# Ranks counted tile by tile in the node pass, second-slot comparisons on ScalarE, final rows in other memory

### What is the reference?

```python
xn = _layernorm(x)
x = x + gnn(xn, edge_index, edge_type, ...) + mix(xn, ...)
# ffn on x2 = _layernorm(x):
weights = (einsum('bsd,do->bso', x2, wr) + br)[..., 0]
k = int(0.5 * s)                      # 1562 of 3125
_, idx = top_k(weights, k)
sel_idx = idx[:, :k - 1]              # the 1561 largest; of equal weights, the lower row first
sel = take_along_axis(x2, sel_idx[:, :, None], axis=1)
y = gelu(sel @ w1 + b1) @ w2 + b2
y = y * take_along_axis(weights, sel_idx, axis=1)[..., None]
processed = zeros_like(x2).at[batch_idx, sel_idx].set(y)
return x + (processed + x2)
```

### What does the change do?

The rank of a row (how many rows stand ahead of it) is counted in the node pass. When the weights of tile r are known, TensorE turns the column into a row that is the same on every partition (into bank 5, which the second half of the FFN's first product uses too), ScalarE copies it beside the accumulator, and VectorE compares it with the tile's weights: against all earlier tiles in three pieces, and against the tile itself in two operations. The eight rounds at the end go. From group 62 on, the one-hot tile of a group's second slot is made on ScalarE as Relu(1 - 8 (key - row)^2), two passes, up to four groups ahead. Final rows lie in memory that the FFN's weights don't occupy, so that they can be made and stored while the last FFN tiles run; 16 tiles are made by VectorE and 9 by GpSimd, in seven stores.

```diff
-        finals = node_w[:, 0:C * TILES].rearrange("p (t n) -> p t n", t=TILES)
...
+        ahead = work[:, 258:258 + 63 * TILES].bitcast(f16).rearrange("p (t n) -> p t n", t=TILES)
+        rank_sums = work[:, 1850:1850 + 4 * TILES].rearrange("p (t k) -> p t k", k=4)
+        ties = work[:, 1960:1960 + 3 * RANK_W]
+        squares = [work[:, 4092 + WIN * k:4092 + WIN * (k + 1)] for k in range(2)]
+        tile_first, rank_totals, ranks = (work[:, 2280 + 32 * k:2280 + 32 * k + TILES] for k in range(3))
+        chosen_w = work[:, 2380:2380 + TILES]
...
+        def row_of(t):
+
+            return planes[:TOK, 0:3, t * TOK + 64:t * TOK + 64 + RANK_W]
+
+        def rows_before(t, k):
+            return planes[:TOK, k, 0:N].rearrange("p (t n) -> p t n", n=TOK)[:, 0:t, 64:64 + RANK_W]
+
+        def in_threes(ap):
+            return ap.rearrange("p (k n) -> p k n", n=RANK_W)
+
+        def final(t):
+
+            if t < 10:
+                return node_w[:, 4096 + C * t:4096 + C * (t + 1)]
+            if t < 22:
+                return rows[:, t - 10, :].bitcast(f32)
+            return work[:, 2512 + C * (t - 22):2512 + C * (t - 21)]
...
+        shared_from = EARLY + 2
+
+        by_vector = [0, 1, 2, 3, 4, 10, 11, 12, 13, 18, 19, 20, 21, 22, 23, 24]
+        by_pool = [5, 6, 7, 8, 9, 14, 15, 16, 17]
+        stores = ((0, 5), (5, 10), (10, 14), (14, 18), (18, 22), (22, 24), (24, 25))
...
-            for c, made in ((0, 5), (3, 5), (1, 10), (4, 10), (2, 15)):
-                sp.wait_ge(added if c >= 3 else chosen, made)
+            for first, end in stores:
+                done, mine = (chosen, by_vector) if first in by_vector else (added, by_pool)
+                sp.wait_ge(done, mine.index(end - 1) + 1)
                 for lo, hi in ((0, 112), (112, TOK)):
-                    sp.dma_start(out[c * 5 * TOK:(c + 1) * 5 * TOK, :].rearrange("(t p) n -> p t n", p=TOK)[lo:hi],
-                                 finals[lo:hi, c * 5:(c + 1) * 5, :]).then_inc(final_stored, 16)
-            sp.wait_ge(final_stored, 16 * 10)
+                    sp.dma_start(out[first * TOK:end * TOK, :].rearrange("(t p) n -> p t n", p=TOK)[lo:hi],
+                                 final_tiles(first, end)[lo:hi]).then_inc(final_stored, 16)
+            sp.wait_ge(final_stored, 16 * 2 * len(stores))
...
-            pool.wait_ge(base2_done, TILES)
-            for k, i in enumerate(range(DVE_TILES, TILES)):
+
+            pool.wait_ge(n_rows_in, TILES * 32)
+            pool.iota(tile_first.bitcast(i32), pattern=[[TOK, TILES]], base=0, channel_multiplier=0).then_inc(firsts_made, 1)
+            pool.wait_ge(weights_chosen, 1)
+            for k, i in enumerate(by_pool):
                 pool.wait_ge(y_weighed, k + 1)
                 t = Tile(None, i)
-                pool.tensor_tensor(finals[:TOK, i, :].rearrange("p (r n) -> p r n", r=RELS), kept(t, 0), kept(t, 1),
+                pool.tensor_tensor(final(i)[:TOK].rearrange("p (r n) -> p r n", r=RELS), kept(t, 0), kept(t, 1),
                                    ALU.add).then_inc(added, 1)
...
+            def keep_row(r):
+                act.wait_ge(row_turned, r + 1)
+                act.activation(row_of(r), in_threes(bank[5][:TOK, 0:3 * RANK_W]), ACT.Copy).then_inc(row_kept, 1)
+
+            def second_hots(first, end):
+
+                for g in range(max(first, shared_from), min(end, GROUPS)):
+                    n = g - shared_from
+                    wait_past(act, second_hot, n - 1)
+                    act.activation(squares[n % 2], keyrow[:, :], ACT.Square, bias=key_t[:, 1, g:g + 1], scale=-1.0)\
+                       .then_inc(hot_squared, 1)
+                    act.wait_ge(group_summed, g * 2 + 2)
+                    act.wait_ge(hot_squared, n + 1)
+                    act.activation(onehot[:, slot_of(g, 1), :], squares[n % 2], ACT.Relu, bias=onesf[:, 0:1], scale=-8.0)\
+                       .then_inc(second_hot, 1)
...
                 s, r, f = t - 1, t - 2, ffn_tile(t)
+                groups = [g + HOTS_AHEAD for g in node_groups(t)]
+                if t == 0:
+                    act.wait_ge(rows_cleared, 1)
+                    second_hots(shared_from, EARLY + HOTS_AHEAD)
+                if groups:
+                    second_hots(groups[0], groups[2])
                 if 0 <= s:
                     act.wait_ge(own_done, s + 1)
                     wait_past(act, gate_done, s)
...
                     act.activation(ta[:TOK, :], u[:TOK, C:C + 1], ACT.Tanh, scale=0.5, bias=gate[:TOK, :])\
                        .then_inc(tanh_done, 1)
+                if groups:
+                    second_hots(groups[2], groups[4])
+                if 0 <= r:
+                    keep_row(r)
                 if f is not None:
                     gelu(f, 0)
                     gelu(f, 1)
+                if groups:
+                    second_hots(groups[4], groups[-1] + 1)
...
             take_turned(TILES - 1)
-            for f in range(ffn_before(TILES + 1), TILES):
-                gelu(f, 0)
-                gelu(f, 1)
-                keep(f)
-
-            act.wait_ge(weights_chosen, 1)
-            act.wait_ge(y_kept, TILES)
-            for i in range(DVE_TILES, TILES):
-                y = kept(Tile(None, i), 0)
-                act.activation(y, y, ACT.Copy, scale=work[:TOK, i:i + 1]).then_inc(y_weighed, 1)
+            keep_row(TILES - 1)
+
+            def weigh_rows(first, end):
+                if first == 0:
+                    act.wait_ge(weights_chosen, 1)
+                    act.wait_ge(y_kept, by_pool[-1] + 1)
+                for i in by_pool[first:end]:
+                    y = kept(Tile(None, i), 0)
+                    act.activation(y, y, ACT.Copy, scale=chosen_w[:TOK, i:i + 1]).then_inc(y_weighed, 1)
+
+            first = ffn_before(TILES + 1)
+            assert first == TILES - 3
+            gelu(first, 0)
+            gelu(first, 1)
+            weigh_rows(0, 2)
+            keep(first)
+            weigh_rows(2, 5)
+            gelu(first + 1, 0)
+            weigh_rows(5, 7)
+            gelu(first + 1, 1)
+            weigh_rows(7, 9)
+            keep(first + 1)
+            gelu(first + 2, 0)
+            gelu(first + 2, 1)
+            keep(first + 2)
...
-                for k in range(2):
+                for k in range(2 if g < shared_from else 1):
...
-                dve.tensor_copy(w_all[:TOK, span(t.i, 1)], wcol[:TOK, :])
+                dve.tensor_scalar(w_all[:TOK, span(t.i, 1)], wcol[:TOK, :], br_rep[:TOK, :], None, ALU.add)\
+                   .then_inc(weight_done, 1)
...
+            def rank_earlier(r, k):
+
+                dve.wait_ge(weight_done, r + 1)
+                wait_past(dve, row_kept, r)
+                wait_past(dve, rank_link, 4 * r)
+                third = ahead[:TOK, 0:r, RANK_W * k:RANK_W * (k + 1)]
+                dve.scalar_tensor_tensor(third, rows_before(r, k), w_all[:TOK, r:r + 1], third, ALU.is_lt, ALU.add,
+                                         accum_out=rank_sums[:TOK, r, k:k + 1]).then_inc(rank_link, 1)
+
+            def rank_own(r):
+
+                dve.wait_ge(row_kept, r + 1)
+                dve.scalar_tensor_tensor(in_threes(ties[:TOK, :]), row_of(r), w_all[:TOK, r:r + 1],
+                                         in_threes(tri[:TOK, 0:3 * RANK_W]), ALU.is_equal, ALU.mult).then_inc(ties_made, 1)
+                dve.wait_ge(ties_made, r + 1)
+                dve.scalar_tensor_tensor(in_threes(ahead[:TOK, r, :]), row_of(r), w_all[:TOK, r:r + 1],
+                                         in_threes(ties[:TOK, :]), ALU.is_lt, ALU.add,
+                                         accum_out=rank_sums[:TOK, r, 3:4]).then_inc(rank_link, 1)
...
                 group(0)
+                earlier(0)
                 if s.exists():
                     invert_counts(s)
                 group(1)
                 if s.exists():
                     combine(s, 0, node)
                 group(2)
+                earlier(1)
                 if s.exists():
                     combine(s, 1, node)
                     weigh(s, node)
-                for q in range(3, 6):
-                    group(q)
+                group(3)
+                earlier(2)
+                group(4)
+                if r >= 0:
+                    rank_own(r)
+                group(5)
...
-            dve.wait_ge(base2_done, TILES)
+            last = TILES - 1
+            for k in range(3):
+                rank_earlier(last, k)
             pick = Links(dve, select_link)
             T, S = TOK, TILES
-
-            def field(at, n):
-                return work[:T, at:at + n]
-
-            w, sign, hi_i, lo_i, hi, lo = (field(32 * k, S) for k in range(6))
-            pick(dve.tensor_scalar(w, w_all[:T, :], br_rep[:T, :], None, ALU.add))
...
+            dve.wait_ge(rank_link, 4 * last + 3)
+            dve.wait_ge(firsts_made, 1)
+            dve.tensor_copy(ranks[:T], tile_first[:T].bitcast(i32))
```

(144 more changed lines are left out.)

### What does the profiler show before the change?

One profiled execution on the slowest core, in us unless ns is written; L12 is line 12 of the kernel. 1 busy time (PEld: TensorE's weight loads), 2 busy tenths in 40 slices (PEclk: granted clock), 3 DMA queues, 4 the chain that ended last, 5 costly groups with the idle time before them and its releaser, 6 DMA issues.

```text
span 610.7 us, 14491 instructions
## 1 busy us (share of the span) xinstructions
PE 536.6 (88%) x4515; PEld 463.4 (76%) x4516; DVE 475.5 (78%) x1893; ACT 255.0 (42%) x694; POOL 412.2 (67%) x443
## 2 busy tenths in 40 slices
PE   2428998979999879999999899999997999999960
PEld 1425665658998768999999789999996999998850
DVE  6984887886567498888777888888889788788765
ACT  2963543325776524344434333333332444443331
POOL 6646777776777777777777777777777777750004
PEclk9668999997999999999999999999998999999995
DMA  9546678784555644444444444444444444440006
GB/s 240 141 135 183 177 203 260 212 253 126 155 156 164 187 135 128 131 129 131 132 132 133 132 129 138 141 134 132 133 130 130 133 131 132 132 116 17 2 1 210
DMA packets 58777, 87.30 MB, mean 143 GB/s; under 512 B 13310, under 2 KB 45581, under 8 KB 58702
## 3 DMA queue, kind: packets, MB, share of 16 engines
q0 software_dynamic: 18816, 51.41, 29.9%
q1 hardware_dynamic: 38864, 33.38, 18.4%
q10 hardware_dynamic: 1022, 1.59, 0.9%
HBM read 70.33 MB, written 16.00 MB: 141 GB/s over the span
## 4 chain that ended last, share of the span: by engine, by line
PE 73%; DVE 14%; ACT 4%; issue 3%; DMA 2%; DVEq 1%; POOL 1%; SPq 0%
PE bank L1541 14%; PE bank L1554 13%; PE bank L1522 13%; PE bank L1326 9%; PE bank L1390 5%; PE bank L1512 3%; PE bank L1474 3%; PE bank L1464 3%; PE bank L1304 2%; PE bank L1330 2%; PE bank L1398 2%; DVE node_w L1291 2%; ACT acc L602 1%; DVE acc L959 1%; DMA acc<-in_x 1%
## 5 line engine op out<-in xcount | busy, mean ns | idle before, releaser
L527 POOL DMA_INDIRECT rows<-table,src_t x392 | 376.7, 961 | 131.6 <-issue 103.0
L1326 PEld LDWEIGHTS bank<-onehot,rows 128*128 128x128 f16 x1568 | 87.0, 99 | 40.0 <-issue 30.7
L1326 PE MATMUL bank<-onehot,rows 128*128 128x96 f16 x1568 | 98.2, 207 | 15.5 <-DVE onehot L899 5.8
L912 DVE TENSOR_TENSOR acc<-bank,acc 128x192 f32 x196 | 69.1, 353 | 45.4 <-PE bank L1330 43.1
L1522 PE MATMUL bank<-node_w,acc 128*125 128x256 f32 x400 | 96.1, 383 | 0.0
L1541 PE MATMUL bank<-ctmp,node_w 128*128 128x125 f32 x800 | 95.6, 277 | 0.3
L1541 PEld LDWEIGHTS bank<-ctmp,node_w 128*128 128x128 f32 x800 | 91.4, 192 | 1.3 <-ACT ctmp L715 1.3
L1554 PE MATMUL bank<-node_w,work 128*125 128x256 f32 x400 | 90.9, 379 | 0.0
L899 DVE TENSOR_SCALAR onehot<-keyrow,key_t 128x96 f16<-128x96 f16 x392 | 83.0, 267 | 7.4 <-PE bank L1330 1.1
L1522 PEld LDWEIGHTS bank<-node_w,acc 128*125 128x125 f32 x400 | 73.2, 188 | 10.2
L1554 PEld LDWEIGHTS bank<-node_w,work 128*125 128x125 f32 x400 | 72.9, 188 | 9.9
(11 more groups left out here) (242 smaller groups left out, 786.5 us busy)
## 6 DMA issues: line engine op xcount, KB each, us to landing
rows<-table,src_t POOLq DMA_INDIRECT x392
xt_d<-acc SPq DMA_DIRECT2D x25, 125.0 KB
work<-xt_d SPq DMA_DIRECT2D x25, 125.0 KB
work<-xn_d SPq DMA_DIRECT2D x24, 128.0 KB
work<-base_d SPq DMA_DIRECT2D x24, 128.0 KB
xn_d<-acc SPq DMA_DIRECT2D x25, 112.0 KB
base_d<-work SPq DMA_DIRECT2D x25, 112.0 KB
out<-node_w SPq DMA_DIRECT2D x5, 560.0 KB
```

What stands on the lines that cost most here:

```text
L527: return pool.indirect_dma_start(into, None, table, bass.IndirectOffsetOnAxis(ap=idx, axis=0))
L912: dve.tensor_tensor(acc4[:, :, :, ds(col, NODES)], sums, acc4[:, :, :, ds(col, NODES)], ALU.add)
L1326: pe.matmul(bank[b][:, h * WIN:(h + 1) * WIN], rows_k[k][:, part * C + h * P:part * C + (h + 1) * P], hot_k[k], start=k == 0 and part == 0 ...
```

### How long did it take before?

| | |
|---|---|
| time, median of 3 runs | 612.42 us (612.3 to 613.19) |
| the profiled execution | 612.55 us, span 610.7 us |
| PE, busy share of the span | 536.6 us, 88% |
| DVE | 475.5 us, 78% |
| ACT | 255.0 us, 42% |
| POOL | 412.2 us, 67% |
| chain that ended last | PE 73%, DVE 14%, ACT 4% |
| 550 to 570 us: PE, DVE, ACT busy | 20.00, 16.34, 8.56 us |
| 590 to 600 us: PE, DVE, ACT busy | 0.71, 8.69, 4.50 us |
| 600 to 611 us: PE, DVE, ACT busy | 0.00, 4.34, 0.00 us |

### What was predicted before the run?

Bound by a TensorE, VectorE and ScalarE cycle closed by the row copy: 612.4 + 72 (node pass) - 13 (end) = 671 us, put at 668 because some counting may fit into waits; range 636 to 696.

### Faster or slower?

The kernel now needs 11.4% more time.

The changed kernel took 685.24 us (median of four runs, 678.4 to 690.34) against 612.81 us before: a ratio of 1.1139, with a 95% interval of 1.1087 to 1.1192, or 72 us more. The ratio is of the fast runs alone, without the slow one of 690.34 us. The profiled execution has a span of 681.8 us against 610.7 us.

What follows compares the result with a forecast made beforehand.

Steps and rivals of the forecast that it cites:

- a cycle through VectorE with no slack: Node pass: VectorE and ScalarE cycle of 14.4 us against a 14.3 us step; the change closes it, adding 3.4 us a step.
- the end gives back 13 us: After the last FFN product: one copy, one final row tile and one small store replace 20.3 us, saving about 13 us.
- the forecast for the pass: Node pass: 3.4 us a step over 21 steps with both a rank row and an FFN tile, +72 us.
- for the copy and the four passes: ScalarE between tanh and second half: five operations, the row copy and four one-hot passes, by 366 ns each 1.8 us.
- for the counts less the comparisons: VectorE inside the cycle: gets 2.4 us of counts and loses three one-hot comparisons, 0.8 us.
- the 25 transposes of weight rows: TensorE in the node pass: 25 extra transposes hide in the waits; 7 us are added if it never waits.
- The counts against earlier tiles: VectorE inside the cycle: two counts, 504 elements each at tile 12, estimated 0.96 us each by 486 ns for 256.
- The two operations for the own tile: VectorE inside the cycle: comparing a tile's weights with itself takes two operations of 0.24 us each.
- The gain of a VectorE comparison less: VectorE inside the cycle: three one-hot comparisons of 260 ns each go away, 0.8 us.
- the last store: End of the kernel: one small store, at most the 6.4 us of before.
- The strongest way to the other side: Node pass: row copy early enough, TensorE never waits, only 7 us of transposes added, 606 us; faster given 0.08.

### Why was the prediction right in its direction and its cause, and short in its sum?

The prediction said: the second half of the FFN's first product will wait for a copy of the weight row that stands in ScalarE's order behind a tanh and four one-hot passes; this closes a cycle through VectorE with no slack, costs 3.4 us in each of 21 steps (72 us), the end gives back 13 us, and the time will be 668 us. It was 685.

- **The cause is the place of that copy, and it is shown.** With the copy alone moved ahead of the tanh, and the same work, the kernel took 625.3 us instead of 685.2. In the changed kernel TensorE waited for the copy 22 times, 60.7 us in all; with the copy moved it never did. That a wait on ScalarE would bind was right: before, the way from the second half over VectorE to the end of the second tanh took 14.4 us and a step 14.3, so whatever was hung behind the tanh and ahead of the second half made the step longer.
- **The step that failed is a term left out: TensorE's clock.** The sum took the matmuls at their durations of before. But behind 12 of the 22 waits on the copy the granted clock was 0.50 to 0.72 over the next 3 us (1.00 is the level of 2.4 GHz, 0.50 that of 1.2 GHz), and the 16 matmuls there took 2.58 to 3.78 us; behind the other ten the clock was 1.00 and they took 2.05 us. That alone is 15.2 us; the forecast for the pass fell 16.2 us short (72 against 88.2). With the copy moved, the 800 matmuls of the first product were busy 96.4 us; in the changed kernel it was 115.1, and 95.6 before. The Trainium skill ("TensorE: Matmul & The Clock Gate", Part 1: The HAM clock gate) says that the gate passes half or all of the clock's pulses, by how busy the engine has been of late; the trace agrees as far as the levels go, with a full clock ahead of a wait, a mean of 0.59 in a stretch behind it, and 1.00 again after that.
- **Taken apart, the cycle shows the same.** Over 18 steps that can be laid side by side before and after, it grew by 4.2 us a step, where 3.4 were forecast. From the end of the tanh to the start of the second half it grew by 1.8 us (forecast 1.8, for the copy and the four passes). From there to VectorE's next sum of a group it grew by 0.9 us (forecast nothing): 0.1 in the eight steps with a full clock, 1.0 to 2.2 in the ten with a low one. From there to the end of the next tanh it grew by 1.5 us (forecast 1.6, for the counts less the comparisons).
- **The 72 us of the pass were 88.2 us.** In TensorE's time they hold 60.7 us of waiting (in 22 steps, where 21 were counted), 19.5 us by which the first product was busy longer, and a net 8.0 us that were not taken apart. Of the 19.5 us, 15.2 stand in the 12 second halves at a low clock; most of the rest is the cut in two, as two halves took 4.0 to 4.1 us at a full clock where one piece took 3.8. That the 25 transposes of weight rows (0.34 us for one) hide in the waits was right in the step at 475 us: the row was in the bank at 475.1, and the copy started only at 479.87. Where there was no wait to hide in, with the copy moved and no counting against earlier tiles, 6 us of the end's 17.1 us were missing; no run shows how much of that is theirs.
- **Three sizes inside the cycle were wrong and partly cancelled.** The counts against earlier tiles went by a mean of 486 ns for 256 elements, so 0.96 us at 504 elements; measured were 0.73 us at 504 elements (252 ns at 42, 1,264 at 1,008). The two operations for the own tile were put at 0.24 us each and took 0.34 and 0.35. The gain of a VectorE comparison less was taken as 260 ns each; but two comparisons in a row took 0.40 us before, and one alone takes about 0.25, so some 0.15 us is won.
- **The two parts of the cycle were rightly named.** With the counts against earlier tiles left out and the copy in its late place, the kernel took 645.1 us and still waited 37.2 us for the copy. With both one-hot tiles on VectorE again, and so no passes between the tanh and the copy, it took 654.2 us and still waited 35.2 us. So neither the counting nor the passes alone make the loss; the late copy puts both on TensorE's path. Taken off that path by the moved copy, the counting still cost 23.6 us: it delays the tanh, and with it the gelu behind it, for which TensorE then waited 17.7 us, against 5.6 without counting. That is 12.1 of the 23.6 us; the rest was not taken apart.
- **The end gave more than forecast.** I allowed up to 6.4 us for the last store, the time that five tiles took; with one tile, the whole way from the last FFN product to the end of the span was 3.2 us instead of 20.3. So 17.1 us came back and not 13.
- **The strongest way to the other side did not come**, in which the copy is early enough and 606 us follow. It was near as a mechanism: it is what moving the copy does, but then the counting kept the time at 625 us.

### What carries over to other kernels?

When a new operation must be done before a busy engine may go on, follow its way back through the program order of the engine that does it: what stands ahead of it there becomes part of the wait, needed or not. Add up the cycle (from an engine's operation through the others back to the same operation in the next step) and compare it with the step's length; if they are equal, each microsecond put into it is paid in every step. Here a copy of 0.26 us that stood behind a tanh cost 60 us over the 22 steps in which TensorE waited for it. ScalarE had time for it ahead of the tanh: in the step at 475 us it was idle for 2.65 us, from 474.9 on, with the row in the bank at 475.1.

### What did the runs show of the hardware that was not expected?

Part of the price of a wait on TensorE came after it, and the length of the wait did not tell whether it would. A wait of 1.91 us that ended at 334.3 us was followed by a clock of 0.53 over 3.6 us, and the 16 matmuls there took 3.65 us; a wait of 3.14 us that ended at 499.5 was followed by a clock of 1.00, and the same matmuls took 2.05. In the step at 480 us the clock was still 1.00 in the 3.2 us in which TensorE was idle, and 0.68 and 0.59 in the 5 us behind, where they took 2.85 us. This happened behind 12 of the 22 waits and came to 15.2 us in the first product's second halves, beside 60.7 us of waiting; the group sums behind them were slowed too (eight matmuls 0.84 us at 482.8 us, 0.50 elsewhere). What decides between the two outcomes no run here shows.
